# Attention items with one block of keys: both pairs' scores in four banks, and maxima subtracted on 32 rows each

### Which function is being tuned?

```python
def attention(q, k, v, mask):            # per sample and head, head size 8
    s = einsum("qd,kd->qk", q, k) / sqrt(8)
    s = where(mask, s, lowest)           # attention 0, and the cross attention 1
    return softmax(s) @ v

# attention: keys                         items   blocks of keys
# 0 self, mask 512x512    512 keys          16      4
# 1 cross                 77 context keys   16      1
# 2 self in windows of 64 tokens            16      1
# 3 cross, top 16 of 77                     16      1
# 4 cross                 77                16      1
# 5 self                  512               16      4
# 6 cross                 77                16      1
# between them: LayerNorm with scale and shift, projections,
# gated residuals, and an MLP (GELU, SwiGLU, GELU) in three of the blocks
```

### What does the change do?

For items with one block of keys:

- The transposed scores of both pairs are made in the first half of quarter 0, in four banks, and only then are the maxima subtracted in all four.
- The parts of the maxima lie 32 rows apart (one group of rows for each of the four heads), so that MINUS needs one matrix, and each product takes 32 rows at its own position of the array where it took 64.
- The maxima are transposed and copied in the first half of quarter 3 (was: quarter 1), except for the top-16 items, where that stays in quarter 2.
- In items with four blocks of keys only the rows change from which the maxima are copied to QS.

```diff
@@ -260,14 +260,14 @@
         return []
     if full(n + 1):
         return [(n + 1, 0, half)] if r == 3 else []
-    return [(n + 1, 0, r // 2)] if r % 2 == 0 and half == 0 else []
+    return [(n + 1, 0, pr) for pr in range(E2)] if r == 0 and half == 0 else []
 
 
 def max_turn(n, r, half):
 
     if r == 0 and half == 1 and full(n + 1):
         return n + 1
-    if 0 <= n + 2 < N and not full(n + 2) and (r, half) == ((2, 1) if ATTS[(n + 2) // ITEMS].get("topk") else (1, 0)):
+    if 0 <= n + 2 < N and not full(n + 2) and (r, half) == ((2, 1) if ATTS[(n + 2) // ITEMS].get("topk") else (3, 0)):
         return n + 2
     return None
 
@@ -354,7 +354,7 @@
         JUNK = sb("JUNK", [PT, 2, L], bf16)
         MP = sb("MP", [PT, 4, NT, PT], bf16)
         MTS = sb("MTS", [PT, 4, L], bf16)
-        MINUS = sb("MINUS", [PT, E2, PT], bf16)
+        MINUS = sb("MINUS", [PT, PT], bf16)
         RC = sb("RC", [PT, 2, NT, G, 2])
         STAT = sb("STAT", [PT, NT, 6])
         MV = sb("MV", [PT, 2, NT, 2])
@@ -510,7 +510,8 @@
                                       MP[:, n % 4, qt, :], IDB[:, :])
                 mm.then_inc(a_filled, 1)
 
-            def t_scores(n, kt, pr):
+            def first_scores(n, kt, pr):
+
                 a = att(n)
                 kind, KP = a["kind"], a["KP"]
                 masked, topk = a.get("mask") and kind == SELF, a.get("topk")
@@ -551,21 +552,34 @@
                                            start=False, stop=ident is IDX)
                             if ident is IDX:
                                 mm.then_inc(a_filled, 1)
-                for e in (1, 0):
-                    o = a_bank[(i + 1 - e) % 4][0:KP, :]
-                    if kind != SELF:
-                        rows = slice(e * HALF64, e * HALF64 + HALF64)
-                        mm = pe.matmul(o, MINUS[rows, pr, 0:KP], MTS[rows, n % 4, :], start=False, stop=not topk)
+
+            def less_maxima(n, pairs):
+
+                KP, topk = att(n)["KP"], att(n).get("topk")
+                for pr in pairs:
+                    for e in (1, 0):
+                        o = a_bank[A_OF["t", n, 0, 2 * pr + e] % 4][0:KP, :]
+                        j = e * HALF64 + pr * HALF64 // 2
+                        mm = pe.matmul(o, MINUS[j:j + HALF64 // 2, 0:KP], MTS[j:j + HALF64 // 2, n % 4, :],
+                                       start=False, stop=not topk, tile_position=(j, 0))
                         if not topk:
                             mm.then_inc(a_filled, 1)
-                for e in (1, 0):
-                    o = a_bank[(i + 1 - e) % 4][0:KP, :]
-                    if topk:
-                        for qt in range(NT):
-                            c, j = qt // 2 * 2 + e, qt % 2 * 2 + pr
-                            mm = pe.matmul(o[:, qt * PT:qt * PT + PT], REST[:, n % 4, c, j, :], IDNEG[:, :],
-                                           start=False, stop=(qt == NT - 1))
-                        mm.then_inc(a_filled, 1)
+                if topk:
+                    for pr in pairs:
+                        for e in (1, 0):
+                            o = a_bank[A_OF["t", n, 0, 2 * pr + e] % 4][0:KP, :]
+                            for qt in range(NT):
+                                c, j = qt // 2 * 2 + e, qt % 2 * 2 + pr
+                                mm = pe.matmul(o[:, qt * PT:qt * PT + PT], REST[:, n % 4, c, j, :], IDNEG[:, :],
+                                               start=False, stop=(qt == NT - 1))
+                            mm.then_inc(a_filled, 1)
+
+            def t_scores(those):
+
+                for n, kt, pr in those:
+                    first_scores(n, kt, pr)
+                if those and att(those[0][0])["kind"] != SELF:
+                    less_maxima(those[0][0], [pr for _, _, pr in those])
 
             def value_of(n, h, t):
 
@@ -609,8 +623,7 @@
                 last = wanted[1:] if full(n) and full(n + 2) else []
                 for m, c in wanted[:len(wanted) - len(last)]:
                     m_scores(m, c)
-                for m, kt, pr in next_scores(n, r, half):
-                    t_scores(m, kt, pr)
+                t_scores(next_scores(n, r, half))
                 for m, c in last:
                     m_scores(m, c)
                 if half and (r == 1 if not full(n) else True) and 0 <= n < N:
@@ -891,7 +904,7 @@
                 if n == 0:
                     act.wait_ge(a_drained, i + 1)
                     for pr in range(E2):
-                        j = HALF64 + pr * MAXP
+                        j = HALF64 + pr * HALF64 // 2
                         act.dma_start(QS[HALF64 + MAXR:HALF64 + ROWS8, n, pr, :], MTS[j:j + MAXP, n, :]
                                       ).then_inc(max_rows[n], 16)
 
@@ -1505,8 +1518,8 @@
                 if n >= 4:
                     pool.wait_ge(a_filled, A_OF["max", n - 4] + 1)
                 mx = V8[:, u, :, :, 0].rearrange("p t (r e) -> p t r e", e=E2)
-                parts = MP[:, u, :, :].rearrange("p t (e x) -> p t e x", e=E2)[:, :, :, 0:2 * E2
-                                                                               ].rearrange("p t e (r s) -> p s t r e", s=2)
+                parts = MP[:, u, :, :].rearrange("p t (e x) -> p t e x", e=E2).rearrange(
+                    "p t e (r x) -> p t e r x", r=E2)[:, :, :, :, 0:MAXP].rearrange("p t e r s -> p s t r e")
                 link(pool.tensor_copy(parts[:, 0], mx))
                 pool.tensor_tensor(parts[:, 1], mx, parts[:, 0], ALU.subtract).then_inc(max_split, 1)
 
@@ -1657,7 +1670,7 @@
                 sp.wait_ge(a_drained, A_OF["max", n] + 1)
                 for e in range(E2 if n else 1):
                     for pr in range(E2):
-                        i = e * HALF64 + pr * MAXP
+                        i = e * HALF64 + pr * HALF64 // 2
                         sp.dma_start(QS[e * HALF64 + MAXR:e * HALF64 + ROWS8, n % NQ, pr, :], MTS[i:i + MAXP, n % 4, :]
                                      ).then_inc(max_rows[n % NQ], 16)
 
@@ -1676,7 +1689,7 @@
                     for s in range(2, B):
                         sp.dma_start(X[:, s, :, :], x[s].rearrange("(t p) c -> p t c", p=PT)).then_inc(ld_x[s], 16)
                     sp.dma_start(W[:, 3:N_W0, :], wts[:, 3:N_W0, :]).then_inc(ld_w1, 16)
-                    sp.dma_start(MINUS[:, :, :], minus_in.bitcast(bf16)).then_inc(ld_minus, 16)
+                    sp.dma_start(MINUS[:, :], minus_in.bitcast(bf16)).then_inc(ld_minus, 16)
                 if AT_W2 <= q < AT_W2 + W2_STEPS:
                     first, last = (N_W0 + (N_WTS - N_W0) * (q - AT_W2 + j) // W2_STEPS for j in range(2))
                     sp.dma_start(W[:, first:last, :], wts[:, first:last, :]).then_inc(ld_w2, 16)
@@ -1807,10 +1820,9 @@
     for i in range(PARTS3):
         select[i * N_ROWS:(i + 1) * N_ROWS, i] = 1
         select[i * N_ROWS:(i + 1) * N_ROWS, PARTS3:] = np.eye(N_ROWS)
-    minus = np.zeros((E2, HALF64, E2, PT), np.float32)
-    for pr in range(E2):
-        minus[:, pr * MAXP:(pr + 1) * MAXP, pr] = -1
-    minus = minus.reshape(PT, E2, PT)
+    minus = np.zeros((E2 * E2, HALF64 // 2, PT), np.float32)
+    minus[:, 0:MAXP] = -1
+    minus = minus.reshape(PT, PT)
     arrays = {
         "x": np.asarray(inputs["x"]), "ctx": np.asarray(inputs["ctx_1024"]),
         "mask_kv": np.asarray(inputs["mask_BxS2_bf1"]), "mask_ss": np.asarray(inputs["mask_SxS_bk0"]),
```

### What does the profiler show before the change?

One profiled execution on the slowest core, in us unless ns is written; L12 is line 12 of the kernel. 1 busy time (PEld: TensorE's weight loads), 2 busy tenths in 40 slices (PEclk: granted clock), 3 DMA queues, 4 the chain that ended last, 5 costly groups with the idle time before them and its releaser, 6 DMA issues.

```text
span 1135.0 us, 23854 instructions
## 1 busy us (share of the span) xinstructions
PE 967.8 (85%) x8053; PEld 440.1 (39%) x8053; DVE 879.2 (77%) x3399; ACT 715.7 (63%) x1309; POOL 230.9 (20%) x423
## 2 busy tenths in 40 slices
PE   7889999999889998766668677888889999888986
PEld 6223333332345566533334343443322222224445
DVE  6789998885555677899999895677879999946432
ACT  1266777777767787622334345667469788797772
POOL 3000010000111122233355653121010213002110
PEclk8599999999999999966669697999899999999998
DMA  6637523220223444201100020225132121222100
GB/s 211 172 78 244 171 87 107 66 79 21 81 79 121 145 139 157 88 31 36 57 20 20 1 66 25 64 67 186 57 113 90 43 84 39 76 66 85 38 11 19
DMA packets 85156, 94.81 MB, mean 84 GB/s; under 512 B 5964, under 2 KB 73771, under 8 KB 84907
## 3 DMA queue, kind: packets, MB, share of 16 engines
q1 hardware_dynamic: 84739, 92.75, 26.2%
q10 hardware_dynamic: 296, 0.53, 0.1%
HBM read 58.03 MB, written 38.21 MB: 85 GB/s over the span
## 4 chain that ended last, share of the span: by engine, by line
PE 52%; DVE 32%; issue 5%; ACT 5%; POOL 4%; DMA 2%; SPq 1%; POOLq 0%; DVEq 0%; ACTq 0%
PE o_bank L592 11%; PE d_bank L491 6%; DVE V L1134 6%; DVE TK L1168 4%; PE a_bank L550 4%; DVE TK L1163 4%; PE a_bank L700 3%; PE d_bank L729 3%; PE a_bank L541 3%; DVE V L1153 3%; DVE V8B L1158 2%; ACT P L881 2%; DVE STAT L1235 2%; PE d_bank L649 2%; DVE XN L1248 2%
## 5 line engine op out<-in xcount | busy, mean ns | idle before, releaser
L881 ACT ACTIVATE P<-a_bank 128x512 f32<-128x512 f32 (+1 forms) x832 | 443.1, 599 | 223.5 <-PE a_bank L558 78.8
L491 PE MATMUL d_bank<-KS,QS 64*128 64x512 bf16 x512 | 182.2, 402 | 20.5 <-DVE V L1134 7.3
L1131 DVE CUSTOM_DVE_ANT_0 JUNK<-d_bank,SHARE 128x512 bf16<-128x512 f32 x256 | 163.8, 686 | 19.5 <-PE d_bank L491 16.4
L1134 DVE TENSOR_REDUCE V<-d_bank 128x1 f32<-128x512 f32 x256 | 160.2, 683 | 11.1 <-PE d_bank L491 10.1
L1510 POOL CAST MP<-V 128x16 bf16<-128x16 f32 x112 | 35.1, 313 | 606.0 <-DVE V L1140 208.3
L592 PE MATMUL o_bank<-P,VW 128*18 128x512 f32 (+3 forms) x1536 | 154.6, 499 | 0.0
L541 PE MATMUL a_bank<-QS,KS 64*128 64x512 bf16 x512 | 140.9, 386 | 9.0 <-DMA QS<-MTS 4.0
L1140 DVE TENSOR_REDUCE V<-d_bank 128x4 f32<-128x308 f32 x192 | 81.9, 471 | 56.9 <-PE d_bank L500 56.9
L491 PEld LDWEIGHTS d_bank<-KS,QS 64*128 64x128 bf16 x512 | 43.4, 95 | 160.4 <-DVE V L1134 62.0
L500 PE MATMUL d_bank<-KC,QS 64*128 64x77 bf16 x1024 | 56.3, 207 | 50.2 <-DVE TK L1163 43.5
L889 ACT ACTIVATE MTS<-a_bank 128x512 bf16<-128x512 bf16 x112 | 67.3, 601 | 32.8 <-PE a_bank L509 32.3
(11 more groups left out here) (168 smaller groups left out, 1680.1 us busy)
## 6 DMA issues: line engine op xcount, KB each, us to landing
QS<-q_scr SPq DMA_DIRECT2D x112, 256.0 KB, 3.3
q_scr<-PARTS SPq DMA_DIRECT2D x28, 384.0 KB, 2.5
KS<-k_scr SPq DMA_DIRECT2D x32, 256.0 KB, 3.4
q_scr<-PARTS SPq DMA_DIRECT2D x28, 256.0 KB, 3.0
KS<-kw_scr SPq DMA_DIRECT2D x16, 256.0 KB, 4.5
q_scr<-PARTS SPq DMA_DIRECT2D x28, 128.0 KB, 2.9
k_scr<-PARTS SPq DMA_DIRECT2D x8, 384.0 KB, 3.0
W<-in_wts SPq DMA_DIRECT2D x8, 320.0 KB, 4.4
```

The source lines that it names most:

```text
L491: mm = pe.matmul(o[:, :], query_of(n, h)[:, qt * PT:qt * PT + PT], key_of(n, h), start=True, stop=True)
L881: act.activation(P[0:KP, i % 2, h, :], a_bank[t % 4][0:KP, :], ACT_EXP, scale=SCALE).then_inc(a_drained, 1)
L1131: mm = dve.tensor_tensor_reduce(JUNK[:, c % 2, :], ps[:, :], MASKN[:, qt, :], 1.0, LOW, ALU.add, ALU.max, o)
L1134: mm = dve.tensor_reduce(o, ps[:, :], AX.X, ALU.max)
```

### What were the times without the change?

| | before |
|---|---|
| median of 3 runs | 1145.92 us (1135.04 to 1149.38) |
| the profiled execution | 1136.79 us, span 1135.0 us |
| TensorE (PE) busy | 967.8 us, 85% |
| VectorE (DVE) busy | 879.2 us, 77% |
| ScalarE (ACT) busy | 715.7 us, 63% |
| GpSimd (POOL) busy | 230.9 us, 20% |
| chain that ended last | PE 52%, DVE 32%, issue 5%, ACT 5%, POOL 4% |

### What was predicted before the run?

The prediction took TensorE to bound the attentions with one block of keys, except the top-16 one, bound by VectorE. From 1146 us, 17 saved and 19 lost to stalls gave about 1148; it predicted 1149 us, range 1130 to 1174.

### What happened to the run time?

New time over old: 1.0438, so slower.

The changed kernel takes 1195.03 us (1194.63 to 1198.69) against 1147.65 us (here the median of four executions): 1.0438 times the kernel before, 95% interval 1.0369 to 1.0507, so it is slower by 47 us. The profiled executions have spans of 1192.8 us and 1135.0 us, further apart than the medians.

The account below looks back on a forecast made before the run.

Parts of the forecast that it names:

- the top-16 one gives and takes nothing: Top-16 attention: VectorE is busy for 59.83 of 60 us, so its 16 items should neither gain nor lose; 64 items count.
- The fourfold products: One-block attentions, 64 items: four products beside one another pay the step once, saving 0.21 to 0.32 us per item.
- Stalls: One-block attentions: TensorE waits for ScalarE's copy or a free bank, 0.55 us per item, 0.3 counted, 19 us back.
- Both kinds of wait: TensorE: next scores wait for the maxima's copy, 0.35 us on average; work needing a bank waits for exponentials, 0.2 per item.
- the discount: Stalls: part falls into existing idle time and the second pair's exponentials come earlier, so 0.3 us of 0.55 counts.
- the sum: Whole kernel: 1146 - 17 + 19, about 1148 us.
- The strongest way to the other side: Stalls paid in full, LayerNorm tile also delaying the second pair: 0.9 us per item, 58 us against 17, 1187 us.
- the range: Whole kernel's time: 1130 to 1174 us around 1149; slower by over 2% had a chance of 0.20.

### Why was the prediction wrong?

The change costs 47 us, where 3 us were forecast, and at most 28. Two causes add up, and a run separates them.

1. **The main cause: the new schedule makes the engines wait, 30 us.** With the maxima still subtracted on 64 rows, the late transposes and the scores of both pairs together took 1177.74 us, 1.0266 times the kernel before. The late transposes alone took 1166.35 us, 1.0163 times, or 19 us: the scores wait for ScalarE's copy of the maxima, 7.6 us in the first cross attention alone. Putting both pairs together adds the other 11 us (the intervals of the two ratios, 1.0093 to 1.0233 and 1.0226 to 1.0306, just touch). By the traces it adds nothing in the plain cross attentions (the first takes 104.4 us for 111.8, the last with the end 124.0 us for 127.7). It costs in the top-16 attention, where the pick of the 16 largest takes 217.5 us for 204.7: TensorE stands for 5.74 and 6.12 us until an MLP job has given up its two banks, and VectorE, which bounds this attention, waits for scores for 13.1 us in place of 0.8. A further 6.4 us lie between this pick and the attention with four blocks of keys; their cause was not followed.
2. **The second cause: the products on 32 rows, 17 us, by way of the clock.** From 64 to 32 rows in the same schedule the time goes from 1177.74 to 1195.03 us and the mean granted clock from 0.907 to 0.917 down to 0.886 to 0.893. In the first cross attention TensorE is idle for 16.4 us on 64 rows and 16.2 us on 32, but busy for 87.96 us at a clock of 1.00 on 64 rows and for 97.39 us at 0.88 on 32, although the maxima themselves take less.

Products on 32 rows have a second price, which the clock does not explain. Where the clock is full, a pair's maxima start 0.33 us behind its scores on 32 rows and 0.21 us on 64. With the layout on 32 rows as the only change the kernel took 1161.62 us against 1140.34 us, 1.0165 times, and this step is an estimated 18 us of the 21. With the four products beside one another it is covered by what they save: 0.90 us from the start of an item's scores to the end of its maxima, for 0.98 us in the same schedule on 64 rows.

Point by point:

- *TensorE bounds the attentions with one block of keys, and the top-16 one gives and takes nothing.* The first half held. The second is a step that failed: the pick of the 16 largest grew from 204.8 to 215.0 us, as VectorE waited 10.7 us for TensorE's scores, for 0.8 us before. The attention with four blocks of keys takes 188.8 us before and after.
- *The fourfold products save 0.21 to 0.32 us per item, 14 to 20 us in all, nearly all on TensorE's path.* This is the step that failed first, and by most: 17 us less were forecast for it, and going to 32 rows cost 17 us more. It counted only the time that the maxima products hold the engine (0.34 us once and not 0.32 us twice), and not the dearer step from the scores to them: from the start of the scores the item takes 0.90 us for the 1.06 us of before, 0.16 us less, an estimated 10 us over 64 items. And it left out what the products do for the clock. The waits that the old products bridged at 2.4 GHz (1.44, 1.41 and 0.62 us, with the products behind them at 1.05 us) were followed, on 32 rows, by the same products at 1.91 us, 1.2 GHz. The saving was more than given back.
- *Stalls cost 0.55 us per item, of which 0.3 us counts: 19 us.* Both kinds of wait are in the trace; the discount was the mistake. With the new schedule on 64 rows TensorE's idle time rises from 9.7 to 16.4 us in the first cross attention and from 18.9 to 25.1 us in the last: 0.4 us per item, an estimated 26 us over 64 items. And that is the net figure, after whatever fell into old idle time.
- *Not in the sum: the clock.* It was left at the level of the kernel before, whose stretches of 60 us stood at 0.91 and 1.00. The schedule alone already ends at 1177.74 us, above the range; the 32 rows bring it to 1195.03 us.
- *The strongest way to the other side, stalls paid in full with 1187 us,* gave the right side for part of the reason: the schedule alone ends at 1178 us, and its waits in the top-16 attention were not among those stalls. That 1187 us lies near the result is luck.

The Trainium skill, "TensorE: Matmul & The Clock Gate", section "Part 1: The HAM clock gate", says that a throttled clock is the default and that the array's recent activity releases it. The traces agree as far as the two levels and the fall behind waits go: 1.05 us becomes 1.91 us for the same products. The same page of the Trainium skill, section "Why this matters for your kernels", says that one product on 32 rows takes as long as one on 128 and that the gain is that several run beside one another. The traces agree for 32 rows against 64: two by two, the maxima products are busy for 73.3 us on 32 rows and 72.2 us on 64; by fours, for 38.3 us on 32 rows and 56.0 us on 64.

That the layout on 32 rows lowers the clock is shown by a pair of kernels that differ in nothing else. Whether it is the rows that do it, or the longer step into these products, is not shown, and no rule for it either; nor is it shown why early transposes with both pairs together are slowest of all, 1.0587 times the kernel before, though they end the waits for the maxima.

### What carries over to other kernels?

A product's own duration is not its whole price. Before you make products thinner in a stretch where TensorE often waits for a microsecond, compare the granted clock with and without: in the same schedule, 18 us less of busy time for the maxima went along with 17 us more in all. Read the step into the thinner products as well as the step out of them. In a ring of four banks, four results at once mean that every other user of the ring has to be drained first: look for the slowest such user (here an MLP job that waits for GpSimd) and for the engine that starves behind it, also in a stage that you took to be unaffected. And a small copy that the next step waits for belongs well ahead of it, not right before it. If several parts are changed together, undo each one alone: here all three looked harmless or useful, and none of them made the kernel faster.

### What did the runs show of the hardware?

- With an unchanged schedule, products on 32 rows in place of 64 (320 of 8053 products) went with a mean granted clock lower by about 0.02: 0.891 to 0.895 for 0.898 to 0.915 in the schedule of before, and 0.886 to 0.893 for 0.907 to 0.917 in that of the change.
- At full clock, two products on 64 rows were followed by two more on 64 rows after 0.21 us, and by two on 32 rows only after 0.33 us; for four behind four it was 0.46 and 0.56 us.
- Waits of 1.4 us with products on 64 rows between them left the clock at 1.00 for 40 us; nearly the same waits with products on 32 rows were followed by stretches at 0.50.
- Products with a matrix of zeros keep the clock up, too: with 46.3 us of them it was 0.903 to 0.915, and 0.886 to 0.893 without.
